# The stage ahead of the attention moved into the first mixture's loop

**Trace summary.** How to read it: one execution, slowest core, us unless ns; L and a number is a source line. 1 busy time by engine, 2 the same in 40 slices (tenths; PEclk the granted TensorE clock), 3 DMA queues, 4 the chain that set the end, 5 groups by cost and what they waited for, 6 DMA issues and landing times. The chain is left out here.

```text
span 1902.8 us, 41824 instructions
## 1 busy us (share of the span) xinstructions
PE 1617.9 (85%) x13051; PEld 1342.1 (71%) x13051; DVE 1069.0 (56%) x4172; ACT 990.5 (52%) x2966; POOL 767.3 (40%) x1339
## 2 busy tenths in 40 slices
PE   7978899988869987999997877689999968886774
PEld 5756677767759965888885645479999945554653
DVE  7933333357736766899998444233333357763431
ACT  5844444446646655766663332236666634442551
POOL 6700000014436755111112766635555544555454
PEclk9989999999969989999997789889999989996887
DMA  4200000000024410000004111112222242201320
GB/s 114 80 1 1 1 1 1 1 26 1 1 63 134 123 46 1 2 3 2 2 3 122 48 38 41 41 51 71 71 71 71 70 116 75 70 24 56 81 75 31
DMA packets 115354, 87.18 MB, mean 46 GB/s; under 512 B 22173, under 2 KB 106032, under 8 KB 115140
## 3 DMA queue, kind: packets, MB, share of 16 engines
q1 hardware_dynamic: 101044, 58.09, 11.3%
q0 software_dynamic: 12800, 26.01, 4.1%
q10 hardware_dynamic: 1296, 0.41, 0.1%
HBM read 56.31 MB, written 28.67 MB: 45 GB/s over the span
## 5 line engine op out<-in xcount | busy, mean ns | idle before, releaser
L1362 ACT ACTIVATE FEAT<-BANKS,FEAT 128x128 f32<-128x128 f32 x544 | 155.6, 369 | 82.6 <-PE BANKS L1315 57.3
L1207 POOL DMA_INDIRECT scratch_made<-FEAT x136 | 147.8, 1087 | 125.4 <-DVE FEAT L1501 122.4
L1062 ACT ACTIVATE EXP<-BANKS,NEGMAX 128x128 f32<-128x128 f32 x512 | 139.3, 384 | 59.0 <-DVE NEGMAX L1074 58.9
L441 ACT ACTIVATE gates<-BANKS,EXP 128x64 f32<-128x64 f32 x384 | 97.4, 314 | 112.5 <-PE BANKS L418 112.5
L1199 POOL DMA_INDIRECT scratch_sent<-FEAT,POS x128 | 124.5, 973 | 74.6 <-DVE POS L1439 39.2
L1315 PE MATMUL BANKS<-FEAT 128*128 128x128 f32 x1088 | 145.3, 277 | 0.0
L1324 PE MATMUL BANKS<-AUX,FEAT 128*128 x1088 | 143.9, 275 | 1.6 <-issue 1.1
L418 PEld LDWEIGHTS BANKS<-AUX,EXP 128*128 128x128 f32 x768 | 95.4, 191 | 69.6 <-DVE AUX L465 69.6
L1324 PEld LDWEIGHTS BANKS<-AUX,FEAT 128*128 128x128 f32 x1088 | 132.4, 192 | 2.0 <-issue 2.0
L1315 PEld LDWEIGHTS BANKS<-FEAT 128*128 128x128 f32 x1088 | 133.8, 194 | 0.0
L991 POOL COPY EXP<-AUX 128x32 f32<-128x32 f32 x256 | 42.5, 212 | 217.2 <-PE BANKS L1037 217.2
(11 more groups left out here) (379 smaller groups left out, 4129.1 us busy)
## 6 DMA issues: line engine op xcount, KB each, us to landing
EXP<-in_L_ffn_W SPq DMA_DIRECT2D x128, 128.0 KB, 2.1
FEAT<-scratch_sent SPq DMA_DIRECT2D x136, 64.5 KB
EXP<-scratch_made SPq DMA_DIRECT2D x32, 256.0 KB
FEAT<-scratch_sent SPq DMA_DIRECT2D x72, 67.5 KB
X<-in_x SPq DMA_DIRECT2D x16, 256.0 KB, 2.8
STAGE<-in_adj SPq DMA_DIRECT2D x16, 256.0 KB, 3.3
scratch_sent<-FEAT,POS POOLq DMA_INDIRECT x192
scratch_made<-FEAT POOLq DMA_INDIRECT x136
```

The lines of the kernel that those rows point to most:

```text
L441: act.activation(gates[:, at, sp_, :], PS[2 * at + par][:, u * B:(u + 1) * B], f, bias=wr["b" + gate]).then_inc(done, 1)
L1062: last = act.activation(tile(EXS[:, par], 4 * k + n), tile(PS[j], c), ACT.Exp, bias=NEGMAX[:, par, 4 * k + n:4 * k + n + 1])
L1207: pool.indirect_dma_start(out=made2, out_offset=bass.IndirectOffsetOnAxis(ap=XI_I[:, t % R_IN, H:ROW2], axis=0), in_=YO[:, t % R_OUT, :], ...
L1362: last = act.activation(tile(HR[:, t % R_H], c), tile(PS[2 + t % 2], c), ACT.Gelu, bias=BT[:, c, t:t + 1])
```

**Timings so far.**

| what | value |
|---|---|
| time, median of 3 runs | 1903.46 us (1902.68 to 1903.53) |
| profiled execution, its span | 1904.88 us, 1902.8 us |
| PE / DVE / ACT / POOL busy, share of the span | 85% / 56% / 52% / 40% |
| DVE, one sequence of `l2a`: statistics L173, aggregation L177 | 0.279 us, 0.157 us |
| DVE, one group of `l2a`: output bias L917, values L921 | 0.693 us, 0.684 us |
| ACT, one group of `l2a`: four normalisations L932, copy L938 | 1.65 us, 0.586 us |
| POOL, once per group of the mixture: addition of `beta` L803 | 1.297 us |

**Computes.**

```python
# L1_ffn: two experts per sequence, their weights from a router
h = gelu(einsum('nd,edf->enf', xf, W1) + b1[:, None, :])
y = einsum('enf,efd->end', h, W2) + b2[:, None, :]
out = einsum('ne,end->nd', w_dense, y).reshape(B, S, D)
out = _layer_norm(out + x, gamma, beta)
...
# L2_gnn, of a layer norm of the new x
q = split_heads(node_state @ Wq.T)
k = split_heads(node_state @ Wk.T)
v = split_heads(node_state @ Wv.T)
...
x = x + _L1_ffn_ref(_layernorm(x), ...)
x = x + _L2_gnn_ref(_layernorm(x), adj, Wq, Wk, Wv, Wo, bo)
```

**Modification.** The parts of `l2a` become parts of `ex1`, at lags 4 (`stats2`), 5 (`aggr2`, and POOL's `dev2` on the last sequence of a group), 9 (`norm2`), 10 (`xT` on PE and ACT), 12 (`bias`), 14 (`values` on PE) and 15 (`values` on DVE). Normalisation, transposes and value matmuls are emitted per sequence, the other parts on the last sequence of a group. The normalised tile lies in `WE` in place of `WA`, and the transposes and values go to PSUM banks 4 to 7. `keep_warm` is gone. The block `l2a` with its barrier is gone too; its removed lines, which the parts above repeat, are left out of the diff here.

```diff
@@ -750,7 +750,8 @@
                 v.tensor_copy(BT1[:].rearrange("p c n -> p (c n)"), PS[5][:, 0:C1 * 2 * B]).then_inc(s.bms, 1)
-        s = sems("ex1", "pad w0 w1 w2 w3 h_ps gelu y_ps fb bet m1 z raw mv var rstd n x1")
+        s = sems("ex1", "pad w0 w1 w2 w3 h_ps gelu y_ps fb bet m1 z raw mv var rstd n x1 "
+                 "raw2 mv2 neg2 var2 rstd2 m2 xn x_ps xT v_ps v x2 scaled")
         R_W1 = 4
         s_w = (s.w0, s.w1, s.w2, s.w3)
@@ -763,6 +764,12 @@
         WkP = room(256, HEADS * HP).rearrange("p (h d) -> p h d", h=HEADS)
         WvT, WoP, bo_b = room(512, H), room(640, H), room(768, H)
         load_a2 = ctx.enter_context(nc.semaphore("load_a2"))
+        VAL = AUX
+        NMR2 = lb("NMR2", [P, 2, G])
+        NEG2 = lb("NEG2", [P, 2, G])
+
+        def after(i):
+            return i // G, i % G, i // G % 2
         with nc.Block() as block:
             @block.sync
             def _(sp):
@@ -808,8 +815,19 @@
                     pool.tensor_tensor(RSB[:, par, 0, 0:1], MVB[:, par, 0, 1:2], epsilon[:, 0:1], ALU.add).then_inc(s.var, 1)
                     pool.wait_ge(s.var, i + 1)
                     pool.tensor_tensor(RSB[:, par, 1, 0:1], RSB[:, par, 0, 0:1], mhalf[:, 0:1], ALU.pow).then_inc(s.rstd, 1)
+
+                def dev2(i):
+                    g, k, par = after(i)
+                    if k == G - 1:
+                        reused(pool, s.xn, g, 2, G)
+                        pool.wait_ge(s.mv2, g + 1)
+                        pool.tensor_scalar(NEG2[:, par], MV[:, par, :, 0], -1.0, None, ALU.mult).then_inc(s.neg2, 1)
+                        inverse_deviation(pool, g, par, MV, RS, s.mv2, s.var2, s.rstd2)
+                        pool.wait_ge(s.rstd2, g + 1)
+                        pool.wait_ge(s.neg2, g + 1)
+                        pool.tensor_tensor(NMR2[:, par], NEG2[:, par], RS[:, par, 1, :], ALU.mult).then_inc(s.m2, 1)
                 pool.wait_ge(load_e1, 3 * 16)
-                in_turn(B, [(1, biased), (3, dev), (0, beta)])
+                in_turn(B, [(1, biased), (3, dev), (0, beta), (5, dev2)])
             @block.tensor
             def _(pe):
@@ -834,8 +852,28 @@
                             last = pe.matmul(tile(bank, k), tile(HB[:, i % 2], k * C1 + c), W2f[:, bass.ds(e * F1 + c * H, H)],
                                              start=(k == 1 and c == 0), stop=(c == C1 - 1))
                     last.then_inc(s.y_ps, 1)
+
+                def xT(i):
+                    g, k, par = after(i)
+                    pe.wait_ge(s.xn, i + 1)
+                    if k == 0:
+                        reused(pe, s.xT, g, 2)
+                    last = pe.transpose(tile(PS[4 + par], k), tile(WE[:, par], k), ident[:])
+                    if k == G - 1:
+                        last.then_inc(s.x_ps, 1)
+
+                def values(i):
+                    g, k, par = after(i)
+                    if i == 0:
+                        pe.wait_ge(load_a2, 12 * 16)
+                    pe.wait_ge(s.xT, g + 1)
+                    if k == 0:
+                        reused(pe, s.v, g, 2)
+                    last = pe.matmul(tile(PS[6 + par], k), cols(FEAT, i, T), WvT, start=True, stop=True)
+                    if k == G - 1:
+                        last.then_inc(s.v_ps, 1)
                 pe.wait_ge(load_e1, 3 * 16)
-                in_turn(B, [(0, up), (1, down)])
+                in_turn(B, [(0, up), (10, xT), (14, values), (1, down)])
             @block.scalar
             def _(act):
@@ -853,7 +891,21 @@
                     act.wait_ge(s.y_ps, i + 1)
                     reused(act, s.z, i, 2)
                     act.activation(M1[:, i % 2, 0:H], tile(PS[2 + i % 2], 0), ACT.Copy, scale=WBC[:, 2 * i:2 * i + 1]).then_inc(s.m1, 1)
-                in_turn(B, [(0, gelu), (1, first)])
+
+                def norm2(i):
+                    g, k, par = after(i)
+                    act.wait_ge(s.m2, g + 1)
+                    if k == 0:
+                        reused(act, s.x_ps, g, 2)
+                    act.activation(tile(WE[:, par], k), cols(X, i, H), ACT.Identity,
+                                   scale=RS[:, par, 1, k:k + 1], bias=NMR2[:, par, k:k + 1]).then_inc(s.xn, 1)
+
+                def xT(i):
+                    g, k, par = after(i)
+                    if k == G - 1:
+                        act.wait_ge(s.x_ps, g + 1)
+                        act.copy(cols(FEAT, g), PS[4 + par]).then_inc(s.xT, 1)
+                in_turn(B, [(0, gelu), (1, first), (9, norm2), (10, xT)])
             @block.vector
             def _(v):
@@ -882,84 +934,40 @@
                     v.wait_ge(s.bet, i // G + 1)
                     v.scalar_tensor_tensor(cols(X, i, H), D1[:, i % 2, 0:H], RSB[:, i % 2, 1, 0:1], cols(X, i, H), ALU.mult, ALU.add
                                            ).then_inc(s.x1, 1)
+
+                def stats2(i):
+                    g, k, par = after(i)
+                    v.wait_ge(s.x1, i + 1)
+                    if k == 0:
+                        reused(v, s.m2, g, 2)
+                    v.bn_stats(STATS[:, par, k, :], cols(X, i, H)).then_inc(s.raw2, 1)
+
+                def aggr2(i):
+                    g, k, par = after(i)
+                    wait_apart(v, s.raw2, i + 1)
+                    last = v.bn_aggr(MV[:, par, k, :], STATS[:, par, k, :])
+                    if k == G - 1:
+                        last.then_inc(s.mv2, 1)
+
+                def bias(i):
+                    g, k, par = after(i)
+                    if k == G - 1:
+                        v.wait_ge(s.xn, G * g + G)
+                        x = cols(X, g).rearrange("p (b h) -> p b h", b=G)
+                        v.tensor_tensor(x, x, bo_b.unsqueeze(1).to_broadcast([P, G, H]), ALU.add).then_inc(s.x2, 1)
+
+                def values(i):
+                    g, k, par = after(i)
+                    if k == G - 1:
+                        v.wait_ge(s.v_ps, g + 1)
+                        v.tensor_copy(cols(VAL, g), PS[6 + par]).then_inc(s.v, 1)
                 v.wait_ge(load_e1, 3 * 16)
-                in_turn(B, [(2, aggr), (1, mix), (3, norm), (3, residual), (1, stats)])
-
-
-        layer()
-        s = sems("l2a", "raw mv var rstd n m xn x_ps xT v_ps v x1 scaled")
...
-                unrolled(NG, [(0, dev)])
-                unrolled(NG, [(0, stats), (2, bias), (3, values)])
                 v.wait_ge(load_a2, 12 * 16)
                 v.tensor_scalar(WqP, WqP, float(HD) ** -0.5, None, ALU.mult).then_inc(s.scaled, 1)
-                unrolled(NG, [(1, xT), (0, norm)])
-                def keep_warm(i, par, half):
-                    pe.matmul(PS[7].rearrange("p (g h) -> p g h", g=G), ident[:], ident[:].unsqueeze(1).to_broadcast([P, G, H]),
-                              start=True, stop=True)
-                unrolled(NG, [(2, values), (0, keep_warm), (1, xT)])
+        layer()
         s = sems("att", "zero half0 half1 qk_ps qk score top ex pT pTa vp pv inv ot y x1")
         SW = HEADS * T
         EXS = EXP[:, 0:2 * SW].rearrange("p (a n) -> p a n", a=2)
```

More of the change, by code:

```diff
@@ L884, in residual @@
                                            ).then_inc(s.x1, 1)
-                v.wait_ge(load_e1, 3 * 16)
-                in_turn(B, [(2, aggr), (1, mix), (3, norm), (3, residual), (1, stats)])
-        layer()
-        s = sems("l2a", "raw mv var rstd n m xn x_ps xT v_ps v x1 scaled")
[L891 to L904, removed]
-                unrolled(NG, [(0, dev)])
[L907 to L921, removed]
-                unrolled(NG, [(0, stats), (2, bias), (3, values)])
@@ L923, in _ @@
+                v.wait_ge(load_e1, 3 * 16)
+                in_turn(B, [(2, aggr), (5, aggr2), (1, mix), (3, norm), (3, residual), (4, stats2), (1, stats), (12, bias), (15, values)])
                 v.wait_ge(load_a2, 12 * 16)
                 v.tensor_scalar(WqP, WqP, float(HD) ** -0.5, None, ALU.mult).then_inc(s.scaled, 1)
[L926 to L938, removed]
-                unrolled(NG, [(1, xT), (0, norm)])
@@ L942, in _ @@
[L942 to L954, removed]
-                def keep_warm(i, par, half):
-                    pe.matmul(PS[7].rearrange("p (g h) -> p g h", g=G), ident[:], ident[:].unsqueeze(1).to_broadcast([P, G, H]),
-                              start=True, stop=True)
-                pe.wait_ge(load_a2, 12 * 16)
-                unrolled(NG, [(2, values), (0, keep_warm), (1, xT)])
+        layer()
```

**Outcome.** The edit cost 1.7% of the run time.

The kernel became slower: 1934.43 us median of 8 runs (1928.16 to 1944.98), against 1902.6 us (1897.04 to 1905.42) for the kernel before on the same chip. The ratio is 1.0174, 95% interval 1.0149 to 1.0200. The profiled execution has a span of 1931.4 us.

The account below looks back on a forecast made before the run. The prediction took the mixture's loop to be bound by the matmul engine PE, busy 39.86 of 40 us. Its terms, -50 + 24 + 12 = -14 us, gave 1889 us, range 1875 to 1902.

Parts of the forecast that it names:

- What falls away: Separate stage, last residual to attention's first matmul: 61.6 us before, 11 us estimated to stay, about 50 us fall away.
- PE's added work: In the mixture's loop: four transposes and four value matmuls add 1.76 us per group, 24 us over some 13.5 groups.
- The stall in the loop: In the loop, POOL's operations ahead of the next sequence's bias add 0.9 us of stall per group, 12 us.
- the strongest way to the other side: Loop: POOL's turn waits for DVE's aggregation, holds back the bias; DVE becomes limit: 13 us per group, 1908 us; slower: 0.09.

**Why the prediction was wrong.**

Forecast were 1889 us, 14 us less than before; measured were 1934.43, 32 us more. The sum had three terms: 50 us that fall away, 24 us of added matmul work, 12 us of stall.

**What falls away: right.** The separate stage and its barrier were said to free about 50 us. From the last residual of the mixture to the first matmul of the attention it was 61.6 us before and 11.6 us after, 49.9 us less. The unread matmuls went with the stage; what they were worth by themselves was not tried.

**PE's added work: right in size.** Four transposes and four value matmuls were put at 1.76 us per group of four sequences. In the best arrangement tried, with POOL's group work in three pieces and most parts further behind their makers, a group takes 10.25 us against 8.64 before, 1.61 more.

**The stall in the loop: this step failed.** The prediction put 0.9 us of further stall on each group, 12 us in all. With 14.15 to 15.0 us a group takes 5.5 to 6.4 us more than before; less 1.76 us of work, the stall is 3.7 to 4.6 us per group. The loop grew by 80.3 us, where 36 were forecast.

The main cause is where POOL's group work (the negation, addition, power and product of the second norm, once per four sequences) stands in POOL's list. POOL's trace shows it about a turn ahead: the bias tile that it began at 736.63 us was read by PE at 740.50. The new work was put in the very turn in which DVE makes its input. So POOL idled 1.90 us for DVE, worked 2.0 us, and only then made the bias tile, in 0.45 us; PE waited for it 14 times, 29.6 us in all. Moving this work one turn later, one number in the list, took the ratio to the kernel before from 1.0174 to 0.9990: 35 us; in the traces the attention's first matmul starts 32.7 us earlier. Adding 1.03 us to it in each group, by a power whose result nothing reads, made it 1.0298.

The prediction did see this mechanism. It named it as the strongest way to the other side, with 13 us per group and 1908 us, and gave a slower kernel a chance of 0.09. It erred in weighing it: of POOL's work (about 2 us) and the wait ahead of it, the sum put 0.9 us on the path and gave no working for that. Even the 13 us of the other way were short of the measured 14.15 to 15.0. POOL had free time (before the change it was busy for 28 of 40 us), but free time in sum says little about an engine that, as here, works its list in order. What had to be asked is when the input is there, what stands behind the wait, and how soon that is read. Also, DVE did not become the limit, as the other way had it: it was busy for 23.3 of 40 us, less than the 28.87 before.

**What was missing: the other just-made results.** Without the hold the change only breaks even: with POOL's work one turn later a group still took 12.12 us, 1.7 us more than 8.64 and the 1.76 of added work, and PE waited 9.1 us in all for tiles that ACT normalises. PE's transpose came in the turn after ACT's normalisation, and ACT makes that only behind its scaling of `down`'s result. In the change a turn without POOL's group work took 2.74 us; with the transposes one turn later, 2.34. Alone that gave no measurable gain (1.0142, interval 1.0094 to 1.0190), as PE's wait for POOL grew from 29.6 to 34.1 us. With POOL's work split over three turns and most parts further behind their makers the ratio was 0.9848. That is 1.5% faster, a gain of the size which 50 us less 14 times 1.61 us gives. That run moved several parts at once, so which of them gave the last 27 us is not shown.

**The clock: a follower.** Groups at the full granted clock took 14.15 us, groups in which it fell for a while to the lower of its two levels (1.2 in place of 2.4 GHz; 0.89 over the group) 14.9 to 15.0. At 0.8 us for about half of the groups that is, as an estimate, some 5 of the 80 us. The fall came behind PE's wait for POOL, and with POOL's work one turn later the clock stood at 1.00 from 580 to 730 us.

The idea behind the change is close to one that the Trainium skill states, on its page "Perfetto Trace Analysis" under "Optimization Strategy": where the most-contended engine changes over time, interleaving the regimes may help. The traces here agree with "may": 1.0174 and 0.9848 for the same operations in different places. They fit the condition only in part, as in the separate stage no engine was full (PE, its unread matmuls included, 42.84 of 57 us, DVE 36.84).

**What to carry to other kernels.**

When a stage is merged into a loop, put each new part at least one turn behind the part that feeds it, and look for every engine at what stands behind the new wait in its list: an engine with idle time can be on the critical path when it waits in front of work for the bottleneck. Cut long work on such an engine into pieces over several turns. Price a stall from the order of the lists and the starts in the timeline, not from busy shares; and a loop that gets slower while all engines get less busy, as here, points to order, and moving the lags is a cheap thing to try.

**What the runs showed of the hardware.**

Where POOL's addition of `beta` (1.27 us) ran, a DVE instruction that started 0.03 us after it took 1.39 us; its median is 0.34. It ended 0.15 us behind POOL's. The Trainium skill has this on its page "SBUF — State Buffer", section "Who interferes with whom": the two engines share a port pair under an exclusive lock, and a DVE instruction with two inputs in SBUF contends with a POOL instruction that reads SBUF. The trace agrees, with 1.05 us more than the median, and the kernel before shows it too (DVE's longest at this place was 1.43 us, again beside the addition of `beta`). It matters here since DVE works without a pause from there to the aggregation that POOL then waits for; no run takes this slowing away, so its share of the loss is not shown.

Not every wait of PE by 2.3 us was followed by the lower clock. A wait of 2.26 us ended at 658.47 us in a group of 14.15 us with the granted clock at 1.00, one of 2.27 us at 745.67 us in a group of 14.92 us at 0.89; the trace shows no rule in their order.
